# Product keys: the sum over heads as accumulating products with the identity, and the scaling of the scores on GpSimd

**Profiler page.** One profiled execution on the slowest core, in us unless ns is written; L12 is line 12 of the kernel. 1 busy time (PEld: TensorE's weight loads), 2 busy tenths in 40 slices (PEclk: granted clock), 3 DMA queues, 4 the chain that ended last, 5 costly groups with the idle time before them and its releaser, 6 DMA issues. The chain is left out here.

```text
span 2335.5 us, 32273 instructions
## 1 busy us (share of the span) xinstructions
PE 1903.4 (81%) x9854; PEld 967.5 (41%) x9854; DVE 1502.9 (64%) x4039; ACT 924.6 (40%) x1172; POOL 499.3 (21%) x387
## 2 busy tenths in 40 slices
PE   4989997666534772899988999699999999999990
PEld 4535554334322440233332333233333326777770
DVE  7468875998995984878775777478777742011002
ACT  4023433323211331166654666366666673212220
POOL 4000001667664555200000000000000041000005
PEclk7999999877765995599998999799999999999995
DMA  4200000000002449201313050403131002112305
GB/s 136 91 1 0 0 0 1 1 1 1 0 0 89 126 133 182 63 1 17 50 18 49 1 65 2 65 2 43 24 43 23 1 1 114 59 67 108 116 12 155
DMA packets 60382, 108.48 MB, mean 46 GB/s; under 512 B 12240, under 2 KB 43216, under 8 KB 57424
## 3 DMA queue, kind: packets, MB, share of 16 engines
q1 hardware_dynamic: 51664, 92.93, 17.0%
q0 software_dynamic: 8576, 13.78, 2.1%
HBM read 70.62 MB, written 35.91 MB: 46 GB/s over the span
## 5 line engine op out<-in xcount | busy, mean ns | idle before, releaser
L1784 DVE TENSOR_REDUCE at_peak<-at_pM 128x1 f32<-128x512 f32 (+3 forms) x1120 | 712.7, 673 | 248.7 <-PE at_pM L1631 143.4
L1734 ACT ACTIVATE at_prob<-at_pS 128x1024 f32<-128x1024 f32 (+3 forms) x640 | 549.9, 897 | 352.7 <-PE at_pS L1657 180.7
L1631 PE MATMUL at_pM<-op_k,op_q 96*128 96x512 bf16 (+3 forms) x1280 | 433.2, 369 | 60.5 <-ACT at_masksb L1723 32.1
L1657 PE MATMUL at_pS<-op_q,op_k 97*128 97x512 bf16 (+3 forms) x1280 | 359.8, 351 | 35.6 <-issue 33.9
L1631 PEld LDWEIGHTS at_pM<-op_k,op_q 96*128 96x128 bf16 x1280 | 118.3, 98 | 445.9 <-DVE at_peak L1784 373.6
L1671 PE MATMUL at_pO<-at_prob,op_v 128*17 128x512 f32 (+3 forms) x2560 | 299.4, 540 | 0.0
L1596 POOL DMA_DIRECT2D op_q<-at_mrow x128 | 61.3, 486 | 900.9 <-ACT at_mrow L1742 895.4
L883 POOL TENSOR_TENSOR pk_prod<-pk_a,pk_ex 128x2048 f32<-128x2048 f32 x32 | 117.9, 3685 | 429.5 <-DVE pk_a L975 429.5
L1657 PEld LDWEIGHTS at_pS<-op_q,op_k 97*128 97x128 bf16 x1280 | 116.2, 99 | 139.7 <-issue 41.1
L1987 PE MATMUL me_pH<-me_xT,ex_w 128*128 128x320 f32 x512 | 140.9, 436 | 0.6 <-DVE me_xT L2035 0.6
L1997 PE MATMUL me_pO<-ex_w,me_h 128*128 128x256 f32 x640 | 139.6, 379 | 0.6 <-ACT me_h L2018 0.6
(11 more groups left out here) (233 smaller groups left out, 2575.9 us busy)
## 6 DMA issues: line engine op xcount, KB each, us to landing
ex_w<-in_w SPq DMA_DIRECT2D x16, 1024.0 KB, 10.0
split_rows<-pj_parts SPq DMA_DIRECT2D x32, 384.0 KB, 3.3
op_q<-split_rows SPq DMA_DIRECT2D x48, 256.0 KB, 9.2
op_k<-split_rows SPq DMA_DIRECT2D x48, 256.0 KB, 19.4
moe_in<-ss_zeros SPq DMA_DIRECT2D x20, 256.0 KB, 3.1
ex_xe<-moe_in SPq DMA_DIRECT2D x8, 640.0 KB, 4.5
moe_out<-me_eo POOLq DMA_DIRECT2D x8, 640.0 KB, 10.3
v_padded<-pj_vp SPq DMA_DIRECT2D x32, 136.0 KB, 2.9
```

Of the source, the lines that this page charges most:

```text
L1631: last = nc.tensor.matmul(bank, q[0:MROW, s, h, i * P:(i + 1) * P], k[0:MROW, s, h, ch * BLK:ch * BLK + width], start=True, stop=ch < qt)
L1657: last = nc.tensor.matmul(pS[:, pair, x, r * P:], k[0:ROWS, s, h, kt * P:(kt + 1) * P], q[0:ROWS, s, h, qt * BLK + r * P:(qt + 1) * BLK], ...
L1734: nc.scalar.activation(prob[:, step % RING, pair * 2:pair * 2 + 2, r * P:], pS[:, pair, :, r * P:], ACT.Exp, scale=HD ** -0.5).then_inc(p_ ...
L1784: nc.vector.tensor_reduce(peak[:, heads[0]:heads[0] + n, qs, ch], pM[:, bank_of(it, u), 0:n * width].rearrange("p (h k) -> p h k", h=n), A ...
```

**Old kernel.**

- median of 3 runs: 2342.05 us (2337.32 to 2343.07)
- span of the profiled execution: 2335.5 us
- busy in the whole span: PE 1903.4, DVE 1502.9, ACT 924.6, POOL 499.3 us
- busy from 420 to 720 us: PE 159.97, PEld 101.93, DVE 277.11, ACT 72.30, POOL 211.19 us
- granted clock from 420 to 720 us: 0.73

**Computes.**

```python
def _L0_ffn_ref(hidden_states, ...):            # product keys: the stage that changes
    q = (hidden_states @ Wq + bq).reshape(B, S, H, QD)         # H = 8 heads, QD = 64
    mean = q.mean(axis=(0, 1, 2))
    var = q.var(axis=(0, 1, 2))
    q = (q - mean) / jnp.sqrt(var + EPS_BN) * bn_gamma + bn_beta
    q0 = _l2norm(q[..., :HALF])
    q1 = _l2norm(q[..., HALF:])
    k0 = _l2norm(sub_key0)
    k1 = _l2norm(sub_key1)
    s0 = jnp.einsum('bshq,kq->bshk', q0, k0)                   # 32 keys each
    s1 = jnp.einsum('bshq,kq->bshk', q1, k1)
    ts0, ti0 = jax.lax.top_k(s0, DTK)                          # DTK = 4
    ts1, ti1 = jax.lax.top_k(s1, DTK)
    comb_s = (ts0[..., :, None] + ts1[..., None, :]).reshape(B, S, H, DTK * DTK)
    comb_i = (ti0[..., :, None] * DIMS[1] + ti1[..., None, :]).reshape(B, S, H, DTK * DTK)
    top_s, pos = jax.lax.top_k(comb_s, TOPK)                   # TOPK = 16: all of them
    idx = jnp.take_along_axis(comb_i, pos, axis=-1)
    w = jax.nn.softmax(top_s, axis=-1)
    down = expert_down[idx]                                    # 256 experts, larger idx clip to the last
    up = expert_up[idx]
    eh = jnp.einsum('bshkd,bsd->bshk', down, hidden_states)
    eh = jax.nn.gelu(eh, approximate=False)
    return jnp.einsum('bshko,bshk->bso', up, eh * w)

x = L0_attn_x                                                  # 2 x 2048 x 256
xn = _layernorm(x)
x = x + _L0_attn_ref(xn, ...) + _L0_ffn_ref(xn, ...)
xn = _layernorm(x)
return x + _L1_attn_ref(xn, ...) + _L1_ffn_ref(xn, ...)
```

**Change tried.** The scores are no longer scaled on VectorE. ScalarE copies the raw scores from `pS` to `s_` (`raw`), and VectorE searches these, since a positive factor for each set leaves the order in it as it is. GpSimd multiplies `s_` by the inverse norms into `ex` (`scale`), and ScalarE takes the exponential in place. GpSimd no longer adds heads: after each product it adds the clipped share to one column of head 0. TensorE forms sum and transposition at once, by eight matmuls with the identity that accumulate in `turned`, where it made one transposition before: 32 matmuls for a pair of tiles in place of 4 transpositions. `add_heads` and `add_last` are gone from VectorE, and the small steps that make `last_w` come ahead of `a0`.

```diff
--- before.py
+++ after.py
@@ -704,9 +704,8 @@
         both = sb("both", [P, 2, PK_HEADS])
         share = sb("share", [P, 2, PK_HEADS])
         a0 = sb("a0", [P, 2, 2, PK_HEADS, ROWS_IN])
-        last_w = sb("last_w", [P, 2, 1])
+        last_w = sb("last_w", [P, 2, 2, 1])
         prod = sb("prod", [P, 2, PK_HEADS, PK_EXP])
-        wt = sb("wt", [P, 2, PK_EXP])
         g = sb("g", [P, 2, DC, BLK])
         gw = sb("gw", [P, DC, 2 * P])
         pQ = c.enter_context(nc.psum_tensor("pk_pQ", [P, 2, BLK], F32))
@@ -717,12 +716,14 @@
         pO = c.enter_context(nc.psum_tensor("pk_pO", [P, BLK], F32))
         turned = pT[:].rearrange("p (e t) -> p e t", e=DC)
         names = ("relay", "piece", "piece_out", "sq_ok", "n2_ok", "root_ok", "norm_turned", "inv_ok", "sc_ok", "s_ok", "ex_ok", "search",
-                 "a0_ok", "multiplied", "prod_ok", "summed", "wt_ok", "turn_ok", "gw_ok", "o_ok", "o_left")
+                 "a0_ok", "multiplied", "prod_ok", "summed", "last_ok", "scaled", "gw_ok", "o_ok", "o_left")
         (relay, piece, piece_out, sq_ok, n2_ok, root_ok, norm_turned, inv_ok, sc_ok, s_ok, ex_ok, search,
-         a0_ok, multiplied, prod_ok, summed, wt_ok, turn_ok, gw_ok, o_ok, o_left) = (sem("pk_" + n) for n in names)
+         a0_ok, multiplied, prod_ok, summed, last_ok, scaled, gw_ok, o_ok, o_left) = (sem("pk_" + n) for n in names)
+        PER_K = 10
         def rounds(engine, step, first=0):
             for i in range(4 * first):
@@ -785,12 +786,14 @@
                         pieces(b + 2 + i // 2, range(QCH))
                     if not (final and i >= 1):
                         scores(n + 3, b + (i + 3) // 2, (i + 3) // 2 % 2, (i + 3) % 2)
-                    pe.wait_ge(wt_ok, n + 1)
                     pe.wait_ge(gw_ok, n + 1)
                     for t in range(2):
+                        pe.wait_ge(prod_ok, n * 2 + t + 1)
                         for e in range(DC):
-                            last = nc.tensor.transpose(turned[:, e, t * P:(t + 1) * P], wt[:, t, e * P:(e + 1) * P], ident[:])
-                    last.then_inc(turn_ok, 1)
+                            for x in range(PK_HEADS):
+                                last = nc.tensor.matmul(turned[:, e, t * P:(t + 1) * P], prod[:, t, x, e * P:(e + 1) * P], ident[:],
+                                                        start=x == 0, stop=x == PK_HEADS - 1)
+                        last.then_inc(summed, 1)
                     if i % 2 and not final:
                         turn_norms(b + 2 + i // 2)
                     pe.wait_ge(gw_ok, n + 2)
@@ -843,37 +846,56 @@
                         act.wait_ge(piece, b * PIECES + QCH + e + 1)
                         nc.scalar.activation(g[:, h, e, :], pQ[:, (QCH + e) % 2, :], ACT.Gelu).then_inc(piece_out, 1)
+                def raw(k, slot):
+                    act.wait_ge(sc_ok, k + 1)
+                    if not isinstance(k, int) or k > 1:
+                        act.wait_ge(search, (k - 2) * PER_K + 3)
+                        act.wait_ge(scaled, k - 1)
+                    nc.scalar.activation(s_[:, slot], pS[:], ACT.Copy).then_inc(s_ok, 1)
                 def exps(k, slot):
-                    act.wait_ge(s_ok, k + 2)
-                    if not isinstance(k, int) or k > 1:
-                        act.wait_ge(prod_ok, k * 2 - 2)
-                    nc.scalar.activation(ex[:, slot], s_[:, slot], ACT.Exp).then_inc(ex_ok, 1)
+                    act.wait_ge(scaled, k + 1)
+                    nc.scalar.activation(ex[:, slot], ex[:, slot], ACT.Exp).then_inc(ex_ok, 1)
                 def step(n, b, i, final):
+                    if not (final and i == 3):
+                        exps(n + 1, (i + 1) % 2)
+                    if not (final and i >= 2):
+                        raw(n + 2, i % 2)
                     if i % 2 == 0 and not final:
                         queries(b + 2 + i // 2, i // 2)
-                    if not (final and i >= 2):
-                        exps(n + 2, i % 2)
                     if i % 2 and not final:
                         roots(b + 2 + i // 2)
                         gates(b + 2 + i // 2, i // 2)
-                for b in range(2):
-                    queries(b, b)
-                    roots(b)
-                    if b == 0:
-                        exps(0, 0)
-                    gates(b, b)
-                    if b == 0:
-                        exps(1, 1)
+                queries(0, 0)
+                roots(0)
+                raw(0, 0)
+                exps(0, 0)
+                gates(0, 0)
+                queries(1, 1)
+                raw(1, 1)
+                roots(1)
+                gates(1, 1)
                 rounds(act, step)
             @block.gpsimd
             def _(pool):
-                with pool.Fori(0, PAIRS // 2) as kk:
-                    for slot in range(2):
-                        k = kk * 2 + slot
+                def scale(k, b, h, slot):
+                    pool.wait_ge(s_ok, k + 2)
+                    pool.wait_ge(inv_ok, b * 2 + 3)
+                    if not isinstance(k, int) or k > 1:
+                        pool.wait_ge(prod_ok, k * 2 - 2)
+                    nc.gpsimd.tensor_tensor(ex[:, slot].rearrange("p t (a k) -> p (t a) k", k=NKEY),
+                                            s_[:, slot].rearrange("p t (a k) -> p (t a) k", k=NKEY),
+                                            inv[:, h, slot * 2 * SETS:(slot + 1) * 2 * SETS].unsqueeze(2).broadcast_to((P, 2 * SETS, NKEY)),
+                                            ALU.mult).then_inc(scaled, 1)
+                def step(k, b, i, final):
+                        slot = i % 2
+                        if not (final and i == 3):
+                            scale(k + 1, b + (i + 1) // 2, (i + 1) // 2 % 2, (i + 1) % 2)
                         pool.wait_ge(a0_ok, k + 1)
                         for t in range(2):
                             pool.wait_ge(summed, k * 2 + t + 1)
@@ -883,41 +905,30 @@
                             nc.gpsimd.tensor_tensor(prod[:, t].rearrange("p h (a b) -> p h a b", a=ROWS_IN),
                                                     first.broadcast_to(shape), second.broadcast_to(shape), ALU.mult).then_inc(multiplied, 1)
-                            pool.wait_ge(multiplied, (k * 2 + t) * 2 + 1)
-                            nc.gpsimd.tensor_tensor(prod[:, t, 0:PK_HEADS // 2], prod[:, t, 0:PK_HEADS // 2],
-                                                    prod[:, t, PK_HEADS // 2:], ALU.add).then_inc(multiplied, 1)
-                            pool.wait_ge(multiplied, (k * 2 + t) * 2 + 2)
-                            nc.gpsimd.tensor_tensor(prod[:, t, 0:PK_HEADS // 4], prod[:, t, 0:PK_HEADS // 4],
-                                                    prod[:, t, PK_HEADS // 4:PK_HEADS // 2], ALU.add).then_inc(prod_ok, 1)
+                            pool.wait_ge(last_ok, k + 1)
+                            pool.wait_ge(multiplied, k * 2 + t + 1)
+                            clipped = prod[:, t, 0, PK_EXP - 1:]
+                            nc.gpsimd.tensor_tensor(clipped, clipped, last_w[:, slot, t], ALU.add).then_inc(prod_ok, 1)
+                scale(0, 0, 0, 0)
+                rounds(pool, step)
             @block.vector
             def _(dve):
-                dve.nop().then_inc(turn_ok, 1)
                 dve.nop().then_inc(o_ok, 1)
                 dve.nop().then_inc(summed, 2)
-                PER_K = 10
                 def inverse(b, h):
                     dve.wait_ge(norm_turned, b + 1)
                     if not isinstance(b, int) or b > 1:
-                        dve.wait_ge(s_ok, b * 2 - 1)
+                        dve.wait_ge(scaled, b * 2 - 2)
                     nc.vector.tensor_scalar(inv[:, h, :].rearrange("p (t m c) -> p t m c", t=SUB, m=QCH),
                                             pI[:].rearrange("p (t m c) -> p t m c", t=SUB, m=QCH)[:, :, :, 0:SETS // QCH],
                                             1e-12, None, ALU.max).then_inc(inv_ok, 1)
                     dve.wait_ge(inv_ok, b * 2 + 2)
                     nc.vector.reciprocal(inv[:, h, :], inv[:, h, :]).then_inc(inv_ok, 1)
-                def scale(k, b, h, slot):
-                    dve.wait_ge(sc_ok, k + 1)
-                    dve.wait_ge(inv_ok, b * 2 + 3)
-                    if not isinstance(k, int) or k > 1:
-                        dve.wait_ge(ex_ok, k - 1)
-                    nc.vector.tensor_tensor(s_[:, slot].rearrange("p t (a k) -> p (t a) k", k=NKEY),
-                                            pS[:].rearrange("p t (a k) -> p (t a) k", k=NKEY),
-                                            inv[:, h, slot * 2 * SETS:(slot + 1) * 2 * SETS].unsqueeze(2).broadcast_to((P, 2 * SETS, NKEY)),
-                                            ALU.mult).then_inc(s_ok, 1)
                 class Search:
@@ -970,36 +981,21 @@
                         self.st.inc(nc.vector.reciprocal(share[:], both[:]))
```

(35 more changed lines are left out.)

**Effect.** Faster: a run takes 2.2% less time than it did.

| | before | changed |
|---|---|---|
| median | 2339.99 us (2337.32 to 2343.07, 4 runs) | 2287.91 us (2284.27 to 2289.18, 4 runs) |
| span of the profiled execution | 2335.5 us | 2282.4 us |
| ratio | | 0.9776, 95% interval 0.9762 to 0.9789 |

The kernel became 52 us faster, 2.2%; 30 us were forecast, and the time lies inside the stated range. One of the four runs of the kernel with a busier TensorE, further down, took 2957 us at a granted clock of 0.64 in place of 0.93, and the numbers given for that kernel leave it out. The first fence is the changed kernel's page: the span, TensorE's share, and the granted clock in 40 slices.

A forecast was written before the change was run, and what follows sets the result against it. VectorE was taken to bound the stage at 20.4 us a step, and TensorE afterwards at an estimated 18.5 us. The 1.9 us less, times 16, is 30 us; 2342 - 30 gives 2312 us, range 2282 to 2342 us.

The forecast's parts named there:

- VectorE bounds the stage: In the kernel before, VectorE sets the 20.4 us step, busy for 277 of 300 us between 420 and 720 us.
- The addition seems to wait for GpSimd's product: VectorE's addition of the clipped share: 3.3 us on two elements, seemingly waiting for GpSimd's product to end.
- TensorE takes over the bound: In the changed stage TensorE sets the step; its work grows from 10.9 to 17.6 us a step.
- The head sum takes 7.8 us: On TensorE, 32 new matmuls a step take 7.8 us, priced from eight score matmuls of that shape at 1.95 us.
- TensorE then holds 17.6 us of work, a step takes 18.5 us, 1.9 us less, and 16 of them give 30 us: In the changed stage, TensorE's 17.6 us plus waits from uneven work give 18.5 us a step on average; 30 us gained.
- A higher clock would give more: In this stretch, a granted clock above 0.73 as TensorE gets busier would add to the gain; no size given.
- The time on the other side, 2352 us with a clock that stays at 0.73: Head sum takes 10.7 us on TensorE's serial path, a step 21 us or more, kernel about 2352 us; slower: chance 0.11.
- The scaling taken from VectorE, 1.2 us a step, counted in the sum of 6.0 us: VectorE loses scaling (1.2 us), two head additions (1.5 us) and the clipped share's addition (3.3 us) from each step.

The follow-up runs named there:

- the kernel with a busier TensorE: The kernel before with 28 identity products added in each step, whose result nothing uses, ahead of TensorE's wait for the sum of the heads: 2314.53 us, ratio 0.9889.

**Why the prediction was right in its direction and short in its size.**

**Main cause.** The gain comes from VectorE, which set the step of the product-key stage. From the first to the last gate product (VectorE's product of the gates with the head sum, one in each step) it was busy for 276 of 306 us, and the change takes from it instructions that were booked at 6.0 us a step. After that TensorE's work, in steps of 16.3 to 20.0 us, set the bound. More than half of the 6.0 us was not work. An addition on two elements took 3.48 us, since it read two SBUF tensors while GpSimd was in a product, and ended with it (569.42 and 569.40 us). With VectorE's instructions only put in another order, so that the addition ran ahead of the product, it took 0.16 us and the kernel 2303.4 us, 36 us less than before; the whole change gave 52 us. In the profiles the last gate product came 31.2 us earlier with the new order and 44.1 us earlier with the change. The change reaches the same by taking every such addition off VectorE. The Trainium skill, "SBUF — State Buffer", section "SBUF: two separate sides", says that a VectorE instruction with two SBUF inputs and a GpSimd instruction that reads SBUF take a shared pair of ports as an exclusive lock, whichever starts first, for its whole length; this trace agrees, with 3.48 us against 0.16 us for the addition. It agrees in the other direction too: a GpSimd addition that began under VectorE's mask took 2.13 us in place of 1.27.

**VectorE bounds the stage: right.** Before the change its longest single wait between 420 and 730 us was 3.9 us; after it, between 420 and 680 us, it waits 48.6 us in 13 steps for the head sum.

**The addition seems to wait for GpSimd's product: right**, by the reordered kernel.

**TensorE takes over the bound: right, but not in every step.** With half of the identity products left out the changed kernel took 2247 us in place of 2288 us, and its steps fell from 20.0 and 16.3 us to 16.4 and 14.2 us. Two of the last four steps, which have neither queries nor gates to make, took 14.0 and 15.0 us in the changed kernel without any wait of VectorE for the head sum.

**The head sum takes 7.8 us: nearly right.** The 32 identity products took 7.31 us in the timeline, and 118.1 / 16 = 7.4 us on average.

**TensorE then holds 17.6 us of work, a step takes 18.5 us, 1.9 us less, and 16 of them give 30 us: the 17.6 us are the step that failed.** The forecast took TensorE's old work of 10.9 us a step from a stretch with a granted clock of 0.73, took off the transpositions and added the head sum, priced from score products of 1.95 us, which took just as long in the changed kernel. Measured from the first to the last gate product, at a granted clock of 0.97, TensorE was busy for 232.2 / 15 = 15.5 us a step. The head sum gave 0.4 us less than its price, and the old work 8.1 us (15.5 - 7.4) where 9.8 (10.9 - 1.1) had been counted: 1.7 us less. The output products alone, the same work as before, fell from 55.0 to 35.1 us, 1.2 us a step. What TensorE waits besides was put at 0.9 us a step and came to 1.6. So the step took 17.1 us on average in place of 18.5, 3.3 us less than the 20.4 us of before. By kind of step, the 11 with queries or gates fell from 21.1 to 18.0 us on average (20.0 and 16.3 us in turn), 34.8 us in all; the last four fell from 18.4 to 14.6 us, 15.2 us in all; 5.9 us were given back ahead of the first gate product. That makes 44 us in the stage.

**A higher clock would give more: the size that the forecast left out.** From 420 to 720 us the clock rose from 0.73 to 0.95 when TensorE became busy. The Trainium skill, "TensorE: Matmul & The Clock Gate", section "What's actually happening", calls the throttled state the default that activity releases; the trace agrees, 0.73 with TensorE busy for 160 of 300 us and 0.95 with 264. Where VectorE sets the step the clock gives little: raising it from 0.73 to 0.91 in the kernel before, with idle products, shortened the 15 steps by only 2.9 us. In the changed kernel TensorE sets the step. In the 11 steps with queries or gates it was busy for 187.2 / 11 = 17.0 us, at a granted clock of 1.00, which is full speed. Before, it was busy there for 140.2 / 11 = 12.7 us at 0.78; with the head sum for the transpositions that would be 12.7 - 1.1 + 7.4 = 19.0 us. The difference of 2.0 us in 11 steps is 22 us, an estimate from these rows. No run held the clock of the changed kernel down, so this share of the gain is not shown by an experiment.

**The time on the other side, 2352 us with a clock that stays at 0.73, didn't come:** with the new work the granted clock was 0.95.

**The scaling taken from VectorE, 1.2 us a step, counted in the sum of 6.0 us: worth nothing here.** With the head sum on TensorE and the scaling left on VectorE the kernel took 2281 us, and 2288 us with the whole change; the intervals of the two ratios overlap, so the times show no gain from the move and do not prove a loss. In the 11 steps with queries or gates VectorE had 2.0 to 5.1 us of slack for it. ScalarE's copy of the raw scores, 1.0 us, stood ahead of the evictions of the queries: TensorE needed 8.0 us for the query products in place of 7.1, in steps that it sets, 20.0 us long in place of 19.1.

**What the prediction did not have.** Some 9 us of the 53.1 us between the profiled spans lie behind the stage: 5.5 us in the projections and 4.1 us in the attention, with the same code, less 0.6 us given back. The attention's part goes with TensorE's idle gaps for "issue", idle time for which the profile shows no reason (28.2 us in place of 33.9 us). What moves those gaps is not settled; the 5.5 us were not followed further. That the total lies inside the stated range owes something to a range of 30 us on either side: the 44 us of the stage alone are about half as much again as the 30 us forecast.

**What to carry to other kernels.**

A tiny VectorE instruction with a duration of microseconds can be a wait, as here: look at which GpSimd instruction ends with it, and try the order of the two before moving work to another engine; here that alone gave 36 us where the whole change gave 52. When a bound moves to TensorE, do not carry its old work over at the duration that it had while TensorE was idle for half the time: here it took 8.1 us a step at a granted clock of 0.97 where 9.8 us at 0.73 had been counted. And take each kind of step (with and without the periodic work) by itself, since another engine can set it: here 20.0, 16.3 and 14.0 us. Then ask of each part of a change whether it relieves the engine that bounds afterwards; the part that does not can lengthen a step, as the copy ahead of the evictions did.

**What the runs showed that was not expected.**

- Code ahead of a stage can change the time of that stage while its own code stays as it is: the attention, from its first to its last exponential, took 955.7 us in the kernel before, 951.6 us in the changed one, 945.9 us with half of the head sum, 951.7 us with the head sum alone and the scaling left on VectorE, 957.5 us with the other order, and 938.0 us with a busier TensorE. TensorE's idle time for "issue" in it was 33.9, 28.2, 22.7, 26.5, 36.2 and 17.8 us. All such gaps of over 1 us that were looked at, ten in three traces, fall where the DMA engines are fully busy (a DMA share of 1.04 to 1.07, and 0.19 over the attention of the kernel before); that they are the cause is not shown. With the busier TensorE 20.3 of the 23.4 us between two profiles thus lie outside the place that was changed, and only the starts of the stages tell.
- Removing the wait at one instruction brought some of it back at the next pair that met: the mask went from 1225 to 2386 ns on average in the reordered kernel, so that a step of about 20.5 us fell by 2.1 us to 18.4, and not by the 3.3 us that the addition had lost.
